# The value product of a group in three portions instead of two, in the last three units

## What was changed

In the units of the last batch with o = 1, 2 and 3 a group's value product is issued in three portions: block 0 behind slot 1 (or 7), blocks 3 and 1 behind slot 2 (or 8), block 2 behind slot 3 (or 9). The order of the blocks and the sums stay as they were. All other units keep two portions, and the other engines' programs stay the same.

```diff
--- before.py
+++ after.py
@@ -530,22 +530,27 @@
             for kinds, oo, fill, n in steps_at(o, k, half, last):
                 pe_pair_step(pe, b, kinds, oo, fill, n)
 
-        def pe_visit(pe, b, o, k, final, first):
-
-
+        def pe_visit(pe, b, o, k, final, first, thin):
+
+
+            one, two = (1, 3) if thin else (2, 2)
             if k == 1 and not first:
-                pe_pv(pe, b, 2 * o - 1, PV_ORDER[:2])
+                pe_pv(pe, b, 2 * o - 1, PV_ORDER[:one])
             if k == 7 and o >= 0:
-                pe_pv(pe, b, 2 * o, PV_ORDER[:2])
+                pe_pv(pe, b, 2 * o, PV_ORDER[:one])
+            if k == 2 and thin:
+                pe_pv(pe, b, 2 * o - 1, PV_ORDER[one:two])
+            if k == 8 and thin:
+                pe_pv(pe, b, 2 * o, PV_ORDER[one:two])
             if k == 1 and o >= 0:
                 pe_max_transpose(pe, b, 2 * o + 1)
             if k == 7 and not final:
                 pe_max_transpose(pe, b, 2 * o + 2)
             if k == 3 and not first:
-                pe_pv(pe, b, 2 * o - 1, PV_ORDER[2:])
+                pe_pv(pe, b, 2 * o - 1, PV_ORDER[two:])
                 pe_out_transpose(pe, b, 2 * o - 2)
             if k == 9 and o >= 0:
-                pe_pv(pe, b, 2 * o, PV_ORDER[2:])
+                pe_pv(pe, b, 2 * o, PV_ORDER[two:])
             if k == 9 and not first:
                 pe_out_transpose(pe, b, 2 * o - 1)
             if k == 11 and final:
@@ -560,7 +565,7 @@
             pe_steps(pe, b, o, k, 0, last)
             pe_fills(pe, b, o, k, 1, final)
             pe_steps(pe, b, o, k, 1, last)
-            pe_visit(pe, b, o, k, final, first)
+            pe_visit(pe, b, o, k, final, first, last and o > 0)
             if o >= 0:
                 pe_singles(pe, b, o, k, last)
             if final and k in FINAL:
```

## The program it belongs to

```python
mod = (_silu(L0_c) @ L0_wmod).reshape(4, 6, 1, -1)          # sa, ca, ga, sb, cb, gb
h = _layernorm(x) * (1 + ca) + sa
q, k, v = (h @ W.T + b for each), split into 32 heads of 16
scores = einsum('bhqd,bhkd->bhqk', q, k) / sqrt(16), causal
att = softmax(scores, axis=-1)
out = einsum('bhqk,bhkd->bhqd', att, v)                     # the value product
x = x + ga * (out @ Wo.T + bo)
h = _layernorm(x) * (1 + cb) + sb
x = x + gb * (h @ W_base.T + b_base + low-rank experts weighted by softmax of a router)
```

## The kernel as it stood

| | us |
|---|---|
| median of 3 runs | 572.34 |
| lowest, highest | 570.14, 572.84 |
| profiled execution, own time | 574.38 |
| its span | 572.2 |
| TensorE matmuls busy in the span | 527.4 |
| VectorE busy | 455.5 |
| ScalarE busy | 310.5 |
| value products (512 columns and other forms), busy | 87.6 |

### One profiled run, no edit

The page is one execution under the profiler, slowest core; times in us unless marked ns, Lnnn a source line. Parts: engine busy times, 40 slices in busy tenths (PEclk is TensorE's granted clock), DMA queues, the critical chain, the costliest instruction groups (busy, mean ns, idle before and its releaser), DMA issues. The chain is left out here.

```text
span 572.2 us, 12777 instructions
## 1 busy us (share of the span) xinstructions
PE 527.4 (92%) x4556; PEld 368.0 (64%) x4556; DVE 455.5 (80%) x1495; ACT 310.5 (54%) x611; POOL 178.9 (31%) x354
## 2 busy tenths in 40 slices
PE   2788799999999999999999999999999988999996
PEld 0577675666676566667566766644545777878884
DVE  4667889889988988997988988776744798779754
ACT  6611567666666766765766766654856033314040
POOL 2160134422323522322443232222744361333200
PEclk9988799999999999999999999966969998999999
DMA  8727444773772946738367486387934442404021
GB/s 277 252 96 106 69 53 70 138 113 60 94 96 39 133 115 90 98 64 108 56 80 103 66 103 87 49 118 247 331 110 170 104 136 38 140 9 152 14 74 74
DMA packets 48340, 61.95 MB, mean 108 GB/s; under 512 B 8820, under 2 KB 24500, under 8 KB 48278
## 3 DMA queue, kind: packets, MB, share of 16 engines
q1 hardware_dynamic: 47510, 60.35, 52.6%
q0 software_dynamic: 768, 0.79, 0.4%
HBM read 26.91 MB, written 8.66 MB: 62 GB/s over the span
## 5 line engine op out<-in xcount | busy, mean ns | idle before, releaser
L668 DVE CUSTOM_DVE_ANT_0 bank<-bank,tri 128x512 f32<-128x512 f32 (+3 forms) x512 | 241.1, 512 | 42.1 <-PE bank L394 38.3
L618 ACT ACTIVATE PR<-bank 128x512 f32<-128x512 f32 (+1 forms) x384 | 192.1, 528 | 75.7 <-PE bank L410 72.0
L782 POOL TENSOR_SCALAR_AFFINE_SELECT PR<-PR 128x256 f32<-128x256 f32 x256 | 97.8, 417 | 273.5 <-ACT PR L618 273.5
L394 PE MATMUL bank<-KS,QS 48*128 48x512 f32 (+3 forms) x512 | 143.5, 342 | 7.5 <-DVE MB L668 3.8
L410 PE MATMUL bank<-QS,KS 50*128 50x512 f32 (+3 forms) x512 | 139.5, 359 | 3.9 <-ACT PR L618 3.6
L471 PE MATMUL bank<-HT,WQ 64*128 64x512 f32 (+1 forms) x372 | 110.0, 405 | 1.6 <-DVE HT L1534 1.5
L471 PE MATMUL bank<-HT,WK 64*128 64x512 f32 (+1 forms) x372 | 109.1, 403 | 0.0
L394 PEld LDWEIGHTS bank<-KS,QS 48*128 48x128 f32 x512 | 88.6, 192 | 28.3 <-issue 11.8
L410 PEld LDWEIGHTS bank<-QS,KS 50*128 50x128 f32 x512 | 82.8, 192 | 19.2 <-ACT PR L618 13.1
L450 PE MATMUL bank<-PR,V 128*17 128x512 f32 (+3 forms) x1024 | 87.6, 463 | 0.0
L668 DVE DVE_READ_ACCUMULATOR2_ANT MB<- 128x1 f32 x512 | 71.4, 139 | 0.0
(11 more groups left out here) (130 smaller groups left out, 554.7 us busy)
## 6 DMA issues: line engine op xcount, KB each, us to landing
QS<-QE SPq DMA_DIRECT2D x90, 128.0 KB, 4.4
KS<-KE SPq DMA_DIRECT2D x90, 128.0 KB, 6.6
ao_dram<-AO SPq DMA_DIRECT2D x16, 256.0 KB, 3.4
wm_late<-in_wmod SPq DMA_DIRECT2D x8, 512.0 KB, 5.5
AON<-ao_dram SPq DMA_DIRECT2D x4, 1024.0 KB, 8.2
X<-in_x SPq DMA_DIRECT2D x16, 256.0 KB, 5.8
out<-T SPq DMA_DIRECT2D x16, 256.0 KB, 2.0
XH<-in_x SPq DMA_DIRECT2D x3, 1024.0 KB, 7.3
```

Of the source, the lines that this page charges most:

```text
L394: mm = nc.tensor.matmul(MX[ring_bank[entry]][:, off:off + n], QS[rows(h, 48), f, j, qb * 128:(qb + 1) * 128], KS[rows(h, 48), f, j, 0:n], ...
L618: nc.scalar.activation(PR[:, gi, 2 * h + jj, FILL_OFF[s]:FILL_OFF[s] + n], ST[h][:, 0:n], ACT.Exp, scale=HD ** -0.5).then_inc(s_ex[h], 1)
L668: last = nc.vector.tensor_tensor_reduce(out=bank_[:, off:off + n], in0=bank_[:, off:off + n], in1=tri[:, L - n:L], scale=1.0, scalar=NEG, ...
L782: last = nc.gpsimd.affine_select(out=part, in_=part, compare_op=ALU.is_ge, fill=0.0, base=0, pattern=[[0, 2], [1, 128]], channel_multiplie ...
```

## Expected

TensorE, busy 88.61 of 94 us in the last three units, sets the pace; 1.34 us of filled waits and earlier transposes, less an unsized VectorE term, gain 1 to 2 us: 570.8 us, range 566.5 to 574.5.

## Measured

About level: a run takes 0.46% more time than it did.

| | before | changed |
|---|---|---|
| median, us | 571.64 (22 runs) | 573.50 (22 runs) |
| lowest to highest, us | 568.88 to 574.95 | 570.95 to 579.54 |
| ratio, 95% interval | | 1.0046 [1.0027, 1.0065] |
| median of the runs' mean granted clock | 0.964 and 0.961 (two sets of 29 runs) | 0.955 |

The changed kernel is about 2 us slower, clear of the noise and just inside half a per cent; the forecast was 1 to 2 us faster.

A forecast was written before the change was run, and what follows sets the result against it.

The forecast's parts named there:

- the moved matmuls fill the gaps: Last three units, between a group's third and fourth slot: the middle portion fills four TensorE waits for ScalarE, together 1.34 us.
- the transpose of the row maxima comes sooner: Last three units: block 3 no longer stands ahead of the transpose, about 0.25 us; two or three groups may gain.
- nothing on the path is put off by the middle portion: Between third and fourth slot: the portion was counted only as filling TensorE's waits for ScalarE; no delay from it was sized.
- VectorE's catching up: Slot 3, last three units: less work behind which VectorE can catch up, a term against the gain, given no size.
- denser work may remove a fall of the clock: Last three units: about 30 us at 1.2 GHz in three falls; denser work may remove one, worth 3 to 5 us.
- a lull in slot 3 brings one more fall: Thinner slot 3 leaves a lull, one more clock fall, about 575 us; slower by over 0.5% was given 0.21.

## Looking back

### Why the prediction was wrong

**The main cause of the slower time is that more of the same work ran with TensorE at 1.2 instead of 2.4 GHz.** Between the first changed value product and that of the final group, the changed kernel took 82.37 us against 80.92. TensorE was busy 2.30 us longer (77.83 against 75.53) on the same matmuls, at a mean granted clock of 0.77 against 0.81, and was idle 0.85 us less. Had the busy time stayed as before, the change would have gained that 0.85 us in these two traces. The timed runs agree: the median of the granted clock was 0.955 in 22 and 0.9545 in 12 runs of the changed kernel, against 0.964 and 0.961 in two sets of 29 runs of before. Time at 1.2 GHz, as twice the missing share of the clock times the span, is then 51 to 52 us against 41 to 44. The lower clock is measured; why it came is open (below). Over the 58 runs of before, a straight line through time and this figure has a slope of 0.29 us for each us at the lower clock; 7 to 11 us are thus worth 2 to 3 us, an estimate from a correlation, where 2 were measured.

**That the moved matmuls fill the gaps: right.** The prediction counted four waits of TensorE for the exponentials, 1.34 us. All four are gone; the waits of score products for ScalarE fell from 3.0 us in 7 to 1.7 us in 3. With three portions in the last five groups only, TensorE's idle time fell by 1.76 us (5.39 to 3.63). Part of that need not be the matmuls' doing: one wait of 0.34 us for VectorE, gone as well, stood where TensorE ran at 2.4 GHz before and at 1.2 GHz now, and a slower TensorE waits less.

**That the transpose of the row maxima comes sooner: right, and no gain is seen from it.** It stood 0.99 instead of 1.21 us behind the start of the first portion in the first changed group; the prediction had 0.25 us, and a gain in two or three groups. That group became slower.

**That nothing on the path is put off by the middle portion: wrong, and worth 0.9 to 1.1 us.** The prediction moved about 1 us of TensorE work between the last product of slot 2 and the first of slot 3 and asked only which engine's gap this fills, not which engine then waits for the product behind it. VectorE does: it stood idle for 1.39 instead of 0.22 us. In the first changed group it also has two projections to evict, so TensorE waited for it afterwards, and the stretch was 6.89 instead of 5.96 us, with VectorE busy 6.73 of it. The prediction named VectorE's catching up as a term against the gain, but gave it no size and took it for small beside the 1 to 2 us. With three portions in this group alone the kernel took 573.02 against 571.76 us (ratio 1.0032 [1.0004, 1.0061]), and in its profile all of the added 1.08 us was TensorE's idle time; with the middle portion inside slot 3, behind a row-maximum product, the delay was gone (5.87 us). In the later groups VectorE was idle for 1.0 to 2.2 us at a time without TensorE waiting for it afterwards.

**That denser work may remove a fall of the clock: wrong, and the step that turned the sign.** The time at 1.2 GHz grew instead. With three portions in the last five groups TensorE had less idle time, yet its busy time rose by 2.24 us (75.53 to 77.77) at a clock of 0.77 against 0.81, and from 380 to 405.6 us it ran at half clock without a gap; the kernel took 571.92 against 571.76 us (1.0003 [0.9978, 1.0028]), so the gain was paid back. In the kernel before, two falls of 10.2 us stood in that place, with TensorE at full clock for 3.4 us between them and again from 401 us on. The prediction's 3 to 5 us for a fall of 10 us holds at its low end at most: by the straight line over the runs of before it is 2.9 us, by the two traces 3.4 us of busy time (2.30 us for 6.8 us more at 1.2 GHz: 37.5 against 30.7), both estimates.

**The other side, that a lull in slot 3 brings one more fall, for about 575 us:** the sign was that of the result, but not the reason. Most of the added time at 1.2 GHz does not follow from VectorE's lull: with the first group alone in three portions the median clock was 0.9595 against 0.961 and the trace's stretch showed 0.81 as before, and with all groups but that one it was 0.953.

The parts add up roughly: the first group's 0.9 to 1.1 us of waiting, 1.76 us less waiting in the other five, 2.2 to 2.3 us of slower clock, together 1.45 us in the stretch, where about 2 us were timed. The last unit alone in three portions took 571.39 against 571.34 us (0.9995 [0.9977, 1.0014]), so the loss needs the portions of the two units ahead of it.

What stays open: why more time is spent at 1.2 GHz with three portions in these two units. It is not one fall in one place: two profiles show a fall of about 30 us in the first two units, two others (one of the changed kernel, of a run of 579.54 us, and that with three portions in the first two units) show the falls of before there and more time at 1.2 GHz in the last unit. The share of each group was not isolated, and two other arrangements (block 3 moved to the second portion; the middle portion inside slot 3) also had a lower median clock (0.958 both) with ratios of 1.0023 [0.9998, 1.0047] and 1.0021 [0.9997, 1.0046], which do not settle it. Each stretch quoted is one execution, and with unchanged code in the first two units one other profile had only about 25 us at 1.2 GHz in the last three units where before had 30; only the medians of the clock stand on many runs. Also open is the largest number: with three portions in the first two units and two in the last, the kernel took 578.27 us (1.0132 [1.0091, 1.0173]), more than with the whole change. Its one profile shows a stop of 2.42 us in the last unit and a further fall of the clock; whether both come in each of its runs is not known, though its median clock, 0.9495, is the lowest of all. The changed kernel has such runs too: 8 of its 34 took 575.9 us or more, all at a clock of 0.953 or lower, while none of the 80 runs of before took over 575.3 us. The one of these eight that was profiled (579.54 us) has a stop of that kind as well, of 1.36 us. How much of the 2 us such stops make up was not measured; the profile whose 82.37 us are quoted (a run of 572.49 us) has none.

### What to carry to other kernels

When work is moved into a gap on one engine, look at the instruction that now stands behind it and ask who waits for it. A gap in which TensorE waits for ScalarE may be the moment in which it has to feed VectorE; put the moved work behind the first product that the other engine needs. And where a stretch runs partly at the lower clock, a gain of 1 to 2 us in idle time can be outweighed by the clock, as the 2.2 to 2.3 us here: compare busy time and idle time at fixed points, and the clock of many runs, before believing either.

### What the runs showed of the hardware

The granted clock had only the levels 0.50 and 1.00, 1.2 and 2.4 GHz, in every trace. In the changed kernel it first fell in these units behind a lull: at 376.3 us, where TensorE was busy 0.97 and 1.23 us of the two stretches of 2 us ahead. But it did not come back with dense work:

```profile
372.00:374.00 2.00, 0.97 (x10) 0.53 (x8) 1.97 (x6) 1.60 (x3) 0.00 (x0) 1.00 0.29 95
374.00:376.00 2.00, 1.23 (x8) 0.70 (x6) 2.00 (x12) 0.78 (x3) 0.53 (x2) 1.00 1.08 143
...
380.00:390.00 10.00, 10.00 (x53) 5.98 (x53) 5.76 (x24) 4.77 (x11) 2.12 (x6) 0.50 1.05 230
390.00:400.00 10.00, 10.00 (x57) 3.99 (x54) 5.27 (x21) 4.21 (x9) 2.93 (x11) 0.50 0.66 232
400.00:407.00 7.00, 7.00 (x80) 4.59 (x80) 5.05 (x20) 5.19 (x11) 3.95 (x7) 0.50 0.97 346
```

For 27 us TensorE is busy all the time, as the profile counts it, and stays at 0.50. In the kernel before it was busy 9.77 of 10.00 us in each of two stretches at 0.50, and the clock came back behind each. The Trainium skill, "TensorE: Matmul & The Clock Gate", section on the HAM clock gate, says that the clock has a half-rate and a full-rate state, that the default is throttled and that activity releases the throttle. The two levels agree with this trace. The release is not seen in these 27 us of work without a gap, and the measurement decides.

TensorE can also stop for its own instructions, it seems. In three profiles it stood still in the last unit with no releaser, for 2.42, 1.36 and 1.23 us. In each of them the 16 KB packet of the instruction queue that came at 424.1 us in the kernel before started only at 434.8, 437.0 and 433.2 us, and the stop ended 2.4 to 2.5 us after its start. In the six other profiles it started between 420.5 and 428.6 us, and none has such a stop in these units. The traces show this coincidence, no run tested it. The Trainium skill, "Runtime: NRT & Kernel Launch", section "Instruction fetch mechanics", says that instructions are fetched in blocks of 16 KiB and that the cost of crossing such a boundary is mostly hidden. The size agrees with the packets (16,384 bytes each); in these three executions the cost was not hidden.
